# An attention stage with one dense probability transpose a block, and an expert-tile program without its loop

**Trace summary.** The page is one execution under the profiler, slowest core; times in us unless marked ns, Lnnn a source line. Parts: engine busy times, 40 slices in busy tenths (PEclk is TensorE's granted clock), DMA queues, the critical chain, the costliest instruction groups (busy, mean ns, idle before and its releaser), DMA issues.

```text
span 399.7 us, 7912 instructions
## 1 busy us (share of the span) xinstructions
PE 335.8 (84%) x2288; PEld 265.4 (66%) x2289; DVE 265.9 (67%) x668; ACT 197.4 (49%) x408; POOL 196.1 (49%) x249
## 2 busy tenths in 40 slices
PE   7989989999999998799999999998970688887600
PEld 2646567777777777799999999995650566532200
DVE  1579585555555545388688877864899636378894
ACT  1755233333333336277787778865820431465520
POOL 0528774333333105608777887256224620158852
PEclk9999999999999999699999999999996689999975
DMA  6999416112112211345364535306400000000001
GB/s 210 357 383 413 165 41 206 53 53 53 53 53 53 46 34 34 119 120 159 103 188 145 158 113 177 120 1 71 36 4 0 1 2 0 0 1 17 18 21 52
DMA packets 24878, 38.26 MB, mean 96 GB/s; under 512 B 4163, under 2 KB 17827, under 8 KB 24211
## 3 DMA queue, kind: packets, MB, share of 16 engines
q1 hardware_dynamic: 22035, 33.01, 27.1%
q0 software_dynamic: 2272, 4.66, 4.2%
q10 hardware_dynamic: 544, 0.26, 0.2%
HBM read 32.21 MB, written 5.70 MB: 95 GB/s over the span
## 4 chain that ended last, share of the span: by engine, by line
PE 59%; DVE 20%; POOL 6%; issue 5%; DMA 5%; ACT 2%; SPq 2%; DVEq 0%; POOLq 0%
PE bank L1017 7%; PE bank L1000 6%; PE bank L1001 6%; PE bank L1098 6%; PE bank L1099 5%; PE bank L1100 5%; PE bank L1009 3%; DVE pz L1668 3%; PE bank L1114 3%; PE bank L1117 2%; PE bank L1116 2%; PE bank L1158 2%; DMA vecs<-in_vecs 2%; DVE var_e L1347 2%; DMA wk<-in_wexp 2%
## 5 line engine op out<-in xcount | busy, mean ns | idle before, releaser
L490 POOL DMA_INDIRECT xg<-h_rows,slot_tok x39 | 37.1, 951 | 50.6 <-PE bank L990 47.0
L1098 PE MATMUL bank<-x1T_hi,w_hi 128*128 128x256 f32 x192 | 56.4, 294 | 0.7 <-DVE x1T_lo L1563 0.4
L1099 PE MATMUL bank<-x1T_lo,w_hi 128*128 128x256 f32 x192 | 55.5, 289 | 0.0
L1100 PE MATMUL bank<-x1T_hi,w_lo 128*128 128x256 f32 x192 | 55.5, 289 | 0.0
L1575 DVE TENSOR_TENSOR hb_lo<-bank,hb_hi 128x512 fp32r<-128x512 f32 x48 | 33.1, 690 | 23.0 <-ACT hb_hi L722 21.5
L507 POOL DMA_INDIRECT yg<-y_rows,pos_u x32 | 35.2, 1099 | 27.0 <-DMA y_rows<-ysb 18.3
L653 ACT ACTIVATE prod<-bank 128x352 f32<-128x352 f32 x39 | 18.1, 464 | 59.4 <-PE bank L1001 59.4
L722 ACT ACTIVATE hb_hi<-bank 128x512 fp32r<-128x512 f32 x48 | 28.7, 599 | 22.9 <-DVE bank L1593 14.3
L1098 PEld LDWEIGHTS bank<-x1T_hi,w_hi 128*128 128x128 f32 x192 | 38.1, 198 | 1.2 <-issue 1.2
L1099 PEld LDWEIGHTS bank<-x1T_lo,w_hi 128*128 128x128 f32 x192 | 38.1, 198 | 0.0
L1100 PEld LDWEIGHTS bank<-x1T_hi,w_lo 128*128 128x128 f32 x192 | 38.1, 198 | 0.0
(11 more groups left out here) (265 smaller groups left out, 810.1 us busy)
## 6 DMA issues: line engine op xcount, KB each, us to landing
wk<-in_wexp SPq DMA_DIRECT2D x16, 512.0 KB, 3.5
w12in<-in_w SPq DMA_DIRECT2D x2, 2048.0 KB
wk<-in_wexp SPq DMA_DIRECT2D x16, 256.0 KB, 2.6
wgu<-in_wgu SPq DMA_DIRECT2D x1, 2816.0 KB, 16.0
y_rows<-ysb SPq DMA_DIRECT2D x39, 64.0 KB, 1.5
wd<-in_wd SPq DMA_DIRECT2D x1, 1536.0 KB, 14.2
xT<-in_xT SPq DMA_DIRECT2D x1, 1024.0 KB, 6.8
h_rows<-h0r SPq DMA_DIRECT2D x4, 256.0 KB, 7.0
```

Source lines behind the costliest of these rows:

```text
L490: nc.gpsimd.indirect_dma_start(out=xg[:, j % 4, :], out_offset=None, in_=h0_rows, in_offset=bass.IndirectOffsetOnAxis(ap=slot_tok[:, j:j + ...
L1098: mm(o, w_hi[k][:, a:a + P], x1T_hi[:, par], start=True, stop=False)
L1099: mm(o, w_hi[k][:, a:a + P], x1T_lo[:, par], start=False, stop=False)
L1100: last = mm(o, w_lo[k][:, a:a + P], x1T_hi[:, par], start=False, stop=True)
```

**Old kernel.**

- device time, median of 3 runs: 401.64 us (398.6, 401.64, 415.42)
- the profiled execution, its own time: 401.64 us
- its span in the profile: 399.7 us
- mean granted TensorE clock: 0.951
- busy: PE, DVE, ACT, POOL: 84%, 67%, 49%, 49%
- chain that ended last, by engine: PE 59%, DVE 20%, POOL 6%, issue 5%, DMA 5%
- expert tiles, first to last down product: about 51 to 149 us
- attention, from its q, k, v products to the last block's turned rows: 274.10 to 332.20 us
- GpSimd's add into x1g (128x2048): 4.50 us, from 309.13 us
- VectorE's var_e of block 1: 3.44 us, from 310.22 us; the same operation of block 2 took 0.17 us

**Task.**

```python
def _L0_ffn_ref(hidden_states, gate_w, Wg, Wu, Wd, Sg, Su, Sd):
    ...
    top_v, top_i = jax.lax.top_k(logits, K)                      # K = 2, E = 8
    top_p = jax.nn.softmax(top_v, axis=-1)
    ...
    d = jnp.einsum('tei,eih->teh', jax.nn.silu(g) * u, Wd)       # I = 352
    ...
def _mha(x, w, b, ow, ob):
    L, N, _ = x.shape                                            # L = 8, N = 256, D = 128
    qkv = x @ w.T + b
    ...
    scores = jnp.einsum('nhld,nhmd->nhlm', q, k) / np.float32(np.sqrt(HD))   # H = 4, HD = 32
    attn = jax.nn.softmax(scores, axis=-1)                       # over the 8 rows l of one n
    o = jnp.einsum('nhlm,nhmd->nhld', attn, v).transpose(2, 0, 1, 3).reshape(L, N, D)
    return o @ ow.T + ob
...
y1 = _ln(x + _mha(x, in_proj_w, in_proj_b, out_proj_w, out_proj_b), ln1_g, ln1_b)
y2 = _ln(y1 + _moe(y1, wg, w1, b1, w2, b2), ln2_g, ln2_b)
x = x + _L0_ffn_ref(_L0_cond_ref(x, ...), ...)
x = x + _L1_ffn_ref(_L1_cond_ref(x, ...), ...)
```

**Change tried.** Attention: the zeroed, block-diagonal buffer `pz` and its four turns a block go; one turn writes all four subgroups' squares densely into `turned`. The value product of a group and head becomes four products of 32x32 by 32 columns, one per subgroup, each subgroup into its own bank (0 to 3), and ScalarE copies the four banks in four operations. Scores use banks 6 and 7 alone. TensorE's order puts the projections of all blocks ahead of the turned rows, and VectorE's and ScalarE's orders follow. GpSimd's add into `x1g` moves ahead of the scaling of probabilities. Eight filler products (`keep_warm`) stand around the last down product of the MLP.

Expert tiles: TensorE's loop over rounds is written out; each tile loads its expert once, one tile ahead, and the packed words go. The diff, with declarations left out:

```diff
@@ -213,6 +211,7 @@
+        turned = acts[:, 2:4].rearrange("p a (j k) -> p a j k", k=HD)
...
@@ -272,7 +271,6 @@
-        pz = sb("pz", [P, 2, BLK * H, P])
...
@@ -530,10 +528,10 @@
-            for par in range(2):
-                nc.gpsimd.memset(pz[:, par], 0.0).then_inc(s_pz0, 1)
             nc.gpsimd.tensor_tensor(cblk[:], c_ge[:].unsqueeze(1).broadcast_to([P, G, D]),
                                     K("own_group").unsqueeze(2).broadcast_to([P, G, D]), ALU.mult).then_inc(s_cblk, 1)
+            pool.wait_ge(s_x1g, 16 * B)
+            nc.gpsimd.tensor_tensor(x1g[:], x1g[:], n2_bc.unsqueeze(1).broadcast_to([P, G, D]), ALU.add).then_inc(s_xb, 1)
...
@@ -569,9 +567,6 @@
-                if q == 0:
-                    pool.wait_ge(s_x1g, 16 * B)
-                    nc.gpsimd.tensor_tensor(x1g[:], x1g[:], n2_bc.unsqueeze(1).broadcast_to([P, G, D]), ALU.add).then_inc(s_xb, 1)
...
@@ -795,8 +790,10 @@
-                nc.scalar.activation(attT[:, blk % 2], bank[2 + blk % 2][:], ACT.Identity,
-                                     bias=bqkv[:, 2:3]).then_inc(s_ae, 1)
+                rows_of_s = attT[:, blk % 2].rearrange("p (t s n) -> p t s n", s=SUB, n=SN)
+                for s in range(SUB):
+                    nc.scalar.activation(rows_of_s[:, :, s, :], bank[s][:, 0:P].rearrange("p (t n) -> p t n", n=SN), ACT.Identity,
+                                         bias=bqkv[:, 2:3]).then_inc(s_ae, 1)
...
@@ -821,11 +818,11 @@
+            values_out(2)
+            values_out(3)
             normalise1(0)
-            values_out(2)
             y1T_out(0)
             normalise1(1)
-            values_out(3)
...
@@ -1027,40 +1024,20 @@
-            for j in range(4):
-                e = expert_of(j)
-                d = expert_of(j - 3) if j >= 3 else None
+            experts = [expert_of(0)]
+            for j in range(SLOT_TILES + 3):
                 if j == 2:
                     shared_down(NB - 1)
                     pe.wait_ge(s_sde, NB)
-                if j >= 2:
-                    turn_hid(j - 2, j % 2, False)
+                if 2 <= j < SLOT_TILES + 2:
+                    turn_hid(j - 2, j % 2, j >= 4)
                 if j >= 3:
-                    down(j - 3, (j - 3) % 2, False, d)
-                gate_up(j, j % 2, j >= 2, e)
-                turn_x(j + 1, (j + 1) % 4, True, (j + 1) // 4 + 1)
-            pe.wait_ge(s_words, 1)
-            with pe.Fori(1, ROUNDS - 1) as jj:
-                for u in range(4):
-                    j = jj * 4 + u
-                    turn_hid(jj * 4 + (u - 2), u % 2, True)
-                    if u == 0:
-
-                        word = pe.value_load(words_i[0:1, bass.ds(jj, 1)], min_val=0, max_val=E ** 7 - 1)
-                    expert = lambda i: ((word >> (3 * i)) & (E - 1))
-                    down(jj * 4 + (u - 3), (u + 1) % 2, True, expert(u))
-                    gate_up(j, u % 2, True, expert(u + 3))
-                    turn_x(j + 1, (u + 1) % 4, True, jj + (2 if u == 3 else 1))
-            for j in range(4 * (ROUNDS - 1), SLOT_TILES + 3):
-                e = expert_of(j) if j < SLOT_TILES else None
-                d = expert_of(j - 3)
-                if j - 2 < SLOT_TILES:
-                    turn_hid(j - 2, j % 2, True)
-                down(j - 3, (j - 3) % 2, True, d)
+                    down(j - 3, (j - 3) % 2, j >= 4, experts[j - 3])
                 if j < SLOT_TILES:
-                    gate_up(j, j % 2, True, e)
+                    gate_up(j, j % 2, j >= 2, experts[j])
                 if j + 1 < SLOT_TILES:
                     turn_x(j + 1, (j + 1) % 4, True, (j + 1) // 4 + 1)
+                    experts.append(expert_of(j + 1))
...
@@ -1142,7 +1119,9 @@
+            keep_warm(5, bank[6], mask_flat)
             gemma_down(B - 1, 5, False)
+            keep_warm(3, bank[6], mask_flat)
...
@@ -1165,15 +1144,15 @@
-            score_bank = [bank[i] for i in (6, 7, 0, 1)]
+            score_bank = [bank[6 + i % 2] for i in range(NB)]
 
             def scores(blk):
 
                 pe.wait_ge(s_qk, blk + 1)
                 pe.wait_ge(s_ka, 2 * (blk + 1))
                 pe.wait_ge(s_kk, 2 * (blk + 1))
-                if blk == 2:
-                    pe.wait_ge(s_qk, NB - 1)
+                if blk >= 2:
+                    pe.wait_ge(s_shift, blk - 1)
...
@@ -1183,24 +1162,22 @@
-            def by_row(ap):
-
-                return ap.rearrange("p (s l n) -> p l s n", s=SUB, l=B)
-
             def values(blk):
-                pe.wait_ge(s_pz, SUB * (blk + 1))
+                pe.wait_ge(s_pz, blk + 1)
                 pe.wait_ge(s_vv, blk + 1)
-                if blk < 2:
+                if blk == 0:
+                    pe.wait_ge(s_qk, NB)
                     pe.wait_ge(s_ka, 2 * NB)
                     pe.wait_ge(s_kk, 2 * NB)
-                if blk >= 2:
-                    pe.wait_ge(s_ae, blk - 1)
+                else:
+                    pe.wait_ge(s_ae, SUB * blk)
                 for j in range(BLK):
                     g = BLK * blk + j
                     for h in range(H):
-                        a = HD * h
-                        last = mm(bank[2 + blk % 2][a:a + HD, P * j:P * j + P], vv[:, g, a:a + HD],
-                                  by_row(pz[:, blk % 2, H * j + h]), start=True, stop=True)
+                        for s in range(SUB):
+                            a, b = HD * h, HD * s
+                            last = mm(bank[s][a:a + HD, HD * j:HD * j + HD], vv[b:b + HD, g, a:a + HD],
+                                      turned[b:b + HD, blk % 2, H * j + h], start=True, stop=True)
...
@@ -1211,7 +1188,7 @@
-                pe.wait_ge(s_ae, q + 1)
+                pe.wait_ge(s_ae, SUB * (q + 1))
...
@@ -1223,6 +1200,8 @@
+                if q < 2:
+                    pe.wait_ge(s_shift, q + 3)
...
@@ -1249,13 +1228,13 @@
-            turn_y(0)
             values(2)
             project(2)
+            values(3)
+            turn_y(0)
+            project(3)
             router(0)
             turn_y(1)
-            values(3)
-            project(3)
...
@@ -1489,14 +1468,6 @@
-            steps = ROUNDS - 2
-            experts_at = lambda i: ecnt[:, bass.ds(1 + i, steps, step=4)]
-            link(v.scalar_tensor_tensor(out=words[:, 1:], in0=experts_at(6), scalar=float(E), in1=experts_at(5),
-                                        op0=ALU.mult, op1=ALU.add))
-            for i in reversed(range(5)):
-                link(v.scalar_tensor_tensor(out=words[:, 1:], in0=words[:, 1:], scalar=float(E), in1=experts_at(i),
-                                            op0=ALU.mult, op1=ALU.add))
-            v.tensor_copy(words_i[:, 1:], words[:, 1:]).then_inc(s_words, 1)
...
@@ -1642,14 +1613,14 @@
-            score_bank = [bank[i] for i in (6, 7, 0, 1)]
+            score_bank = [bank[6 + i % 2] for i in range(NB)]
 
             def shift_scores(blk):
                 dve.wait_ge(s_S, blk + 1)
                 scored = score_bank[blk][:].rearrange("p (j k) -> p j k", k=HD)
                 link(v.tensor_reduce(smax[:, blk % 2], scored, AX.X, ALU.max))
                 if blk >= 2:
-                    dve.wait_ge(s_pz, SUB * (blk - 1))
+                    dve.wait_ge(s_pz, blk - 1)
...
@@ -1660,12 +1631,9 @@
-                dve.wait_ge(s_pz0, 2)
                 if blk >= 2:
                     dve.wait_ge(s_O, blk - 1)
-                for s in range(SUB):
-                    a = HD * s
-                    v.transpose(pz[a:a + HD, blk % 2, :, a:a + HD], pr[a:a + HD, blk % 2]).then_inc(s_pz, 1)
+                v.transpose(turned[:, blk % 2], pr[:, blk % 2]).then_inc(s_pz, 1)
...
@@ -1678,6 +1646,7 @@
+                    dve.wait_ge(s_YT, NB - 2)
...
@@ -1705,8 +1674,8 @@
+            residual(3)
             logits_out(1)
-            residual(3)
```

More of the change, by code:

```diff
@@ L170, in block_kernel @@
         eslot = sb("eslot", [P, SLOT_TILES], I32)
-        words = sb("words", [P, ROUNDS - 1])
-        words_i = sb("words_i", [P, ROUNDS - 1], I32)
         sul = cw[0:SC, 0].rearrange("p e d -> p (e d)").rearrange("p (a n) -> p a n", a=2)
@@ L318, in block_kernel @@
         s_lo0, s_hhi, s_hlo = sem("first_lo"), sem("gemma_hid_hi"), sem("gemma_hid_lo")
-        s_x1lo, s_b1w2, s_words = sem("x1T_lo_ready"), sem("b1_w2_terms"), sem("expert_words")
+        s_x1lo, s_b1w2 = sem("x1T_lo_ready"), sem("b1_w2_terms")
         s_gu1, s_gl, s_m1, s_dn, s_z = (
@@ L324, in block_kernel @@
             sem(n) for n in ("kz_zeroed", "bq_scaled", "qk_product", "q_ready", "keys_ready_vector", "keys_ready_scalar"))
-        s_S, s_V, s_shift, s_vv, s_exp, s_rd, s_pn, s_pz0, s_pz, s_O = (
+        s_S, s_V, s_shift, s_vv, s_exp, s_rd, s_pn, s_pz, s_O = (
             sem(n) for n in ("scores_product", "v_product", "scores_shifted", "v_ready", "probs_exp",
-                             "rden_ready", "probs_scaled", "probs_blocks_zeroed", "probs_turned", "o_product"))
```

(1 more changed line is left out.)

**Estimate beforehand.** TensorE was taken to pace the expert tiles, VectorE first in attention. From 401.6 us, 3 for tiles and 9 for attention left about 390, nearer 382 if small products overlap well; predicted 389 us, range 381 to 396.

**After the run.** The edit saved 3.9% of the run time.

The changed kernel takes 387.11 us (median of 12 runs, 385.12 to 396.15) where the kernel before took 405.71 us (12 runs, 398.6 to 415.42). The ratio is 0.9608, 95% interval 0.9555 to 0.9661: 3.9% faster, some 15.7 us of 401.6. The profiled executions differ by 399.7 - 384.3 = 15.4 us.

What follows compares the result with a forecast made beforehand.

Steps and rivals of the forecast that it cites:

- Expert tiles: TensorE's tiles: written out with one expert load a tile ahead, 2.35 us instead of 2.46; 3 us on 28 tiles.
- The short turn: Attention on VectorE: one dense turn of 0.72 us replaces four taking 2.89; 8.7 us fall away, not all arriving.
- The four copies of 128 columns: Attention, between value products and projection: 0.28 us each, or about 1.3 us with gaps.
- The value products: Attention on TensorE: 128 records a block instead of 32, taking 4.3 us, at best perhaps 3.2.
- the fear that the small products would make the kernel slower: Attention: 32x32 products at about twice the record rate, 8.6 us a block, time near 409 us; slower had chance 0.03.
- What follows it keeps its length: Behind attention's last residual: stays as long as before, so the residual's 8.5 to 9 us earlier start reaches the end.
- attention's forecast 9 us: Attention's share of the sum: last residual starts near 317 instead of 325.65, 8.5 to 9 us earlier.
- GpSimd's add moved out of the way: Attention: GpSimd's large add no longer stands in the way of the last residual, expected near 317; no separate size.

**Why the prediction was right in its direction and near in its size.**

**The main cause.** The kernel is 15.4 us faster in the profiled executions, 5.7 us of it from TensorE's expert tiles without their loop and 8.8 us from attention (0.9 us in the MLP between them is near that stage's spread). In attention a block's turn takes 0.71 us instead of 2.89, and the new order lets TensorE go on with later blocks instead of waiting for the norm of the first; they act only together. With the loop alone put back the tiles took 92.32 instead of 86.91 us. With the turn alone made in four operations again attention took 60.67 instead of 52.97 us, with the old order alone 60.26; the kernel before took 61.74. The start of the last residual, VectorE's addition that opens the last block's norm, shows it without the clock's spread behind it: 53.23 us into attention before, 40.69 after, 46.89 with the four turns, 50.61 with the old order. GpSimd's add, moved ahead, is worth a smaller part: 42.54 with it put back.

**Expert tiles: mechanism right, term mis-sized.** I forecast 3 us, from 2.46 us a tile in the loop to 2.35 with one load. Measured: 2.29 us a tile and 5.7 us. What went wrong is the remainder I left for the load. A tile's expert load showed no cost at all, whether it stood a tile ahead or at the tile's own head (86.91 and 86.39 us for the stage). The profile before held that answer: two of the four tiles of each loop round, at 2.30 and 2.29 us, had no load in front of them, and the other two carried the whole 0.65 us of the round. I had also counted 28 tiles where the loop held 32, and nothing for the three tiles written out behind it, which took 2.99, 2.40 and 2.38 us and now take 2.29 each, 0.9 us of the 5.7.

**The short turn: right.** 8.7 us less on VectorE was forecast, with part of it not arriving; 0.71 us a turn was measured against 0.72 estimated. When the turn was made in four operations of 32 partitions, these took 2.90 us again, 0.72 each, and 6.1 to 7.7 us of attention came back. The four copies of 128 columns took 1.14 us, near the 1.3 forecast.

**The value products: wrong by a factor of two to three.** "128 records a block where 32 took 1.08 us: at that rate 4.3 us, at best perhaps 3.2." They took 1.39 us, 10.9 ns a record where the larger ones took 34. So TensorE's products, copies and projections didn't pace the blocks as I had said. TensorE was done with the value products of all four blocks at 297.20 us and then stood 3.46 us for the normalised rows of block 0; the last block's projection behind them ran at a granted clock of 0.50, 1.92 us for its first half where another block's took 1.16, and the last residual followed at 306.52 behind block 0's logits. That is 12.5 us earlier in its stage and not 8.5 to 9, and the fear that the small products would make the kernel slower, to 409 us, had no ground. The Trainium skill, "TensorE: Matmul & The Clock Gate", section "Wait — 56ns, not 53.3ns?", says that start-to-start never drops below about 25 ns however small the product; 128 records at that distance would be an estimated 3.2 us by that page, and the measured 1.39 us decides against it here (21.7 ns even for each of the 64 products of two records). Part 3 of the same page of the Trainium skill, "Packing small matmuls — row/col tiling", says that products in different 32x32 tiles of the array overlap, which agrees with the 10.9 ns. The records before went to four places of the array and the new ones go to sixteen, which I could have read from the kernel; that this is the reason is argued, as no run changes the places alone.

**"What follows it keeps its length": the step that failed the other way.** Attention took 61.74 us before and 52.97 after, so from the start of the last residual to the last logit copy it was 61.74 - 53.23 = 8.5 us before and 52.97 - 40.69 = 12.3 us after. The last normed rows were ready at 312.36 us, but the eight filler products in TensorE's order, which only keep it busy, started only at 312.98 and ran at a mean of 0.43 us to 316.4. Before, they started 2.5 us behind the last residual, took 1.89 us and hid under VectorE's norm of the last block; now they start 6.5 us behind it, as the residual came forward by more than TensorE's work in front of them, and take 3.42 us at the lower clock. This 3.8 us cancelled what the value products had given too much, so that attention's forecast 9 us came out at 8.8 is luck, the sum of two opposite misses. Taking the fillers out shortened attention to 50.68 us, but only 1.2 us of that lay behind the last residual, and it lengthened what follows from 65.5 to 67.76, where the granted clock stayed at its lower level, 1.2 GHz, until 327 us: they delay, and they pay for it.

**GpSimd's add moved out of the way: right.** In the changed kernel it stands in front of the scaling of block 0, which waits 4.1 us for it, and in the chain of waits it looks like a loss. Put back between the Newton steps, it started the last residual 1.7 to 1.9 us later, and attention took 56.69 us, 2.1 to 3.7 more. Before, the same add ran beside an operation of VectorE (var_e) that took 3.44 us instead of 0.17, and that is gone:

```profile
309.13 4.50 POOL L574 TENSOR_TENSOR x1g<-x1g,vecs 128x2048 f32<-128x2048 f32 x1
...
310.22 3.44 DVE L1347 TENSOR_SCALAR var_e<-mv 128x4 f32<-128x4 f32 x1
```

The Trainium skill, "SBUF — State Buffer", section "SBUF: two separate sides", says that VectorE and GpSimd share a pair of ports, which some kinds of VectorE operation need: whichever operation starts first has it for its whole length, and the other is fully blocked. The trace before agrees, with var_e ending at 313.66 as the add ended at 313.63. Not every operation is held: in the changed kernel VectorE's reduction and subtraction of the scores (128x512, read from a bank) took 0.69 us each beside the add, their usual length.

**Open.** Within the loop's cost, the packed word with its unpacking and the loop's own register work weren't told apart. The value products with their four copies, the changed score banks, the zeroing that fell away and the new fillers at the end of the MLP weren't run alone. And 1.6 us of attention vary between executions of the same attention program: the granted clock over the 8 us from just ahead of the last residual was 0.71 where it took 52.97 us and 0.50 where it took 54.55.

**What to carry to other kernels.**

When an operation on the pacing engine gets shorter, look in the order of every in-order engine for what stands in front of its consumer: here the short turn without the new order left attention at 60.26 us, 1.5 less than before, and the new order with the slow turn at 60.67, and both together gave 52.97. Price fillers again whenever the wait that covered them shrinks. And read a loop's cost tile by tile: the tiles without the load showed the attainable pace, 2.29 us, before anything was changed.

**What the runs showed of the hardware that wasn't expected.**

- Products of 32x32 weights by 32 columns, spread over sixteen places of the array, went at 10.9 ns a record (128 in 1.39 us, fp32, two records a product), against 34 ns (32 in 1.08 us) for 128x32 weights by 128 columns in four places; the granted clock was 1.00 in both.
- A load of a register from SBUF once a tile cost TensorE nothing visible in a stream of matmuls; tiles with two took 0.1 us more, and one packed word a round of four, with the loop, 0.65 us.
- TensorE was idle for 3.46 us before 300.66; the granted clock averaged 0.58 of full over the 8 us around and behind it, the eight records of a projection's first half took 1.92 us where they took 1.16 at 2.4 GHz, and eight 128x512 bf16 fillers took 3.42 us where the same eight took 1.89 before.
- GpSimd's 4.5 us operation held a VectorE operation of 0.17 us for 3.44 us, and in another kernel one for 0.59 us, to within 0.04 us of its own end; VectorE's operations that read a bank beside it weren't held.
